# Node sums of a graph layer by TensorE on turned input tiles, in place of VectorE's weighted reductions

### What does this kernel compute?

```python
HW = h @ W
row, col = (edge_index[0], edge_index[1])
s = HW @ a[:OUT_F, 0]
t = HW @ a[OUT_F:, 0]
e = jax.nn.leaky_relu(s[row] + t[col], negative_slope=ALPHA)
m = jax.ops.segment_max(e, row, num_segments=N_NODES)
ex = jnp.exp(e - m[row])
den = jax.ops.segment_sum(ex, row, num_segments=N_NODES)
att = ex / den[row]
agg = jax.ops.segment_sum(att[:, None] * h[col], row, num_segments=N_NODES)
```

### What was edited?

VectorE's `node_sum` and the spread of `wa` are gone. For each of the ten tiles of `x`, TensorE turns the four 125 x 128 parts into a side bank, ScalarE copies the bank to `turned_in`, and two chunks later TensorE multiplies the four turned parts by the two columns of `wa`, into columns 500 and up of a side bank, which no other use of that bank touches. After the last product ScalarE copies the ten pairs of columns to `st`; TensorE's next side-bank work waits for that. The order of the side banks' uses is changed to match. The buffer `wab` is gone, `weighed` has moved to another region, `turned_in` has its place, and there is a semaphore `st_summed`. The diff without these declarations:

```diff
@@ -111,13 +111,14 @@
 
 
 ROUNDS = ((0, 4), (4, 8), (8, J))
-SPREAD_AT = (15, 16)
-SUM_AT = 26
+X_AT = (32, 34, 37, 39, 42, 49, 51, 54, 56, 59)
+BEHIND = 2
+SLOPES_AT = 66
 TURN_AT = tuple((BLOCK_DONE[b] + 8, BLOCK_DONE[b] + 9, BLOCK_DONE[b] + 11) for b in range(J - 1))
 T_ROW_AT = (70, 72, 74)
 S_ROW_AT = (87, 89, 91)
 SIDES = [use for _, use in sorted(
-    [(k, ("w", i)) for i, k in enumerate(SPREAD_AT)] +
+    [(k, ("x", j)) for j, k in enumerate(X_AT)] +
     [(k, ("turn", b, r)) for b in range(J - 1) for r, k in enumerate(TURN_AT[b])] +
     [(k, ("t_row", r)) for r, k in enumerate(T_ROW_AT)] + [(k, ("s_row", r)) for r, k in enumerate(S_ROW_AT)])]
 SIDES += [("z_row", r) for r in range(len(ROUNDS))]
...
@@ -133,6 +134,16 @@
     return 6 + SIDES.index(use) % 2
 
 
+
+
+def st_place(j):
+
+    before = [i for i in range(j) if side_bank("x", i) == side_bank("x", j)]
+    return side_bank("x", j), 4 * P + 2 * len(before)
+
+
+ST_RUNS = [(min(run), len(run)) for run in
+           [[j for j in range(J) if side_bank("x", j) == 6 + i] for i in range(2)]]
 
 
 def at_least(eng, sem, value):
...
@@ -662,10 +673,11 @@
             act.activation(ones_r[:, :], ones[:, :], ACT.Copy).then_inc(consts_v, 1)
             act.activation(twice_r[:, :], ident[:, :], ACT.Copy, scale=2.0).then_inc(consts_v, 1)
 
-            def take_weights(i):
-
-                act.wait_ge(side_ready, side("w", i) + 1)
-                act.activation(wab[:, i, :], ps[0:P, side_bank("w", i), :], ACT.Copy).then_inc(side_taken, 1)
+            def take_turned_in(j):
+
+                act.wait_ge(side_ready, side("x", j) + 1)
+                act.activation(turned_in[:, j % 2, 0:FT * P], ps[:, side_bank("x", j), 0:FT * P],
+                               ACT.Copy).then_inc(side_taken, 1)
 
             def take_row(name, r, row, done):
 
...
@@ -696,8 +708,14 @@
             for k in range(TIMELINE + 1):
                 if k in BLOCK_DONE[:J - 1]:
                     take_block(BLOCK_DONE.index(k))
-                if k in SPREAD_AT:
-                    take_weights(SPREAD_AT.index(k))
+                if k in X_AT:
+                    take_turned_in(X_AT.index(k))
+                if k == X_AT[-1] + BEHIND:
+                    act.wait_ge(st_summed, 1)
+                    for j in range(J):
+                        bank, at = st_place(j)
+                        last = act.activation(st[:, :, j], ps[0:P, bank, at:at + 2], ACT.Copy)
+                    last.then_inc(st_ready, 1)
                 if k in T_ROW_AT:
                     take_row("t_row", T_ROW_AT.index(k), t_b, t_row_ready)
                 if k in S_ROW_AT:
...
@@ -1062,17 +1080,6 @@
                                          scale=1.0, scalar=0.0, op0=ALU.mult, op1=ALU.add,
                                          accum_out=wa[:, i, t:t + 1]).then_inc(wa_ready, 1)
 
-            def node_sum(n):
-
-                i, j = 1 - n // J, n % J
-                if n == 0:
-                    dve.wait_ge(x_in, 16 * len(BANDS))
-                    dve.wait_ge(side_taken, side("w", 1) + 1)
-                at_least(dve, st_ready, n - 1)
-                dve.tensor_tensor_reduce(out=weighed[0:P, n % 2, :], in0=x_f[:, j, :], in1=wab[:, i, :],
-                                         scale=1.0, scalar=0.0, op0=ALU.mult, op1=ALU.add,
-                                         accum_out=st[:, i, j:j + 1]).then_inc(st_ready, 1)
-
             def onehot_src(k):
                 dve.tensor_scalar(oh_one[:, :], iota[:, 0:128], ec[:, 0, bass.ds(k, 1)], None, ALU.is_equal)
 
...
@@ -1099,13 +1106,11 @@
                     stray_edges()
                 if WEIGH_AT <= k < WEIGH_AT + 2 * FT:
                     weight_sum(k - WEIGH_AT)
-                if SUM_AT <= k < SUM_AT + 4 * J and (k - SUM_AT) % 2 == 0:
-                    node_sum((k - SUM_AT) // 2)
                 if k == 10:
                     dve.wait_ge(viol_sum, 1)
                     dve.tensor_scalar(flag[:, :], ps[0:1, 3, 0:1], 1.0, None, ALU.min).then_inc(flag_ready, 1)
-                if k == SUM_AT + 2 * J:
-                    dve.wait_ge(st_ready, J)
+                if k == SLOPES_AT:
+                    dve.wait_ge(st_ready, 1)
                     dve.tensor_scalar(tl[:, :], st[:, 1, :], SLOPE, None, ALU.mult).then_inc(slopes, 1)
                 for g, (at, apart, rows) in enumerate(LARGEST_AT):
                     if at <= k < at + apart * rows and (k - at) % apart == 0:
...
@@ -1557,13 +1562,23 @@
 
                 at_least(pe, side_taken, side(*use) - 1)
 
-            def spread_weights(i):
-
-                side_free("w", i)
-                pe.wait_ge(wa_ready, (i + 1) * FT)
-                for t in range(FT):
-                    last = spread(pe, ps[0:P, side_bank("w", i), t * 128:(t + 1) * 128], wa[:, i, t:t + 1], 128)
+            def turn_in(j):
+
+                side_free("x", j)
+                for u in range(FT):
+                    last = pe.transpose(ps[:, side_bank("x", j), u * P:(u + 1) * P],
+                                        x_f[:, j, u * 128:(u + 1) * 128], ident[0:P, 0:P])
                 last.then_inc(side_ready, 1)
+
+            def weigh_in(j):
+
+                bank, at = st_place(j)
+                pe.wait_ge(side_taken, side("x", j) + 1)
+                for u in range(FT):
+                    last = pe.matmul(ps[0:P, bank, at:at + 2], turned_in[:, j % 2, u * P:(u + 1) * P], wa[:, :, u],
+                                     start=u == 0, stop=u == FT - 1)
+                if j == J - 1:
+                    last.then_inc(st_summed, 1)
 
             def spread_round(name, r, column):
 
...
@@ -1601,22 +1616,28 @@
                     pe.wait_ge(viol_step, 4)
                     pe.matmul(ps[0:1, 3, 0:1], viol[:, 1:2], ones[0:P, 0:1], start=True, stop=True)\
                       .then_inc(viol_sum, 1)
-                if k in SPREAD_AT:
-                    if k == SPREAD_AT[0]:
+                if k in X_AT:
+                    if k == X_AT[0]:
                         pe.wait_ge(edges_ready, 1)
-                    spread_weights(SPREAD_AT.index(k))
+                        pe.wait_ge(x_in, 16 * len(BANDS))
+                        pe.wait_ge(wa_ready, 2 * FT)
+                    turn_in(X_AT.index(k))
+                if k - BEHIND in X_AT:
+                    weigh_in(X_AT.index(k - BEHIND))
                 if k in T_ROW_AT:
                     if k == T_ROW_AT[0]:
-                        pe.wait_ge(st_ready, J)
+                        pe.wait_ge(st_ready, 1)
                     spread_round("t_row", T_ROW_AT.index(k), lambda j: st[:, 1, j:j + 1])
                 if k in S_ROW_AT:
                     if k == S_ROW_AT[0]:
-                        pe.wait_ge(st_ready, 2 * J)
+                        pe.wait_ge(st_ready, 1)
                     spread_round("s_row", S_ROW_AT.index(k), lambda j: st[:, 0, j:j + 1])
                 for b in range(J - 1):
                     if k in TURN_AT[b]:
                         r = TURN_AT[b].index(k)
                         side_free("turn", b, r)
+                        if k >= X_AT[-1] + BEHIND:
+                            pe.wait_ge(st_ready, 1)
                         if r == 0:
                             pe.wait_ge(fast.staged, b + 1)
                         turn_round_h(pe, side_bank("turn", b, r), r).then_inc(side_ready, 1)
```

More of the change, by code:

```diff
@@ L219, in gnn_kernel @@
         bsc = keep("bsc", [128, FT, 2], F32)
-        (e_i, e_f, a_row, crc) = region(
+        (e_i, e_f, a_row, weighed, crc) = region(
             "place_0", 25088,
             [("e_i", [EROWS, 2, EH * P], I32), ("e_f", [EROWS, 2, EH * P], F32),
-             ("a_row", [1, 2 * F], F32)],
+             ("a_row", [1, 2 * F], F32), ("weighed", [128, 2, F], F32)],
             [("crc", [P, J, NP], U16)])
@@ L258, in gnn_kernel @@
             [("hh", [128, FT, W], R32), ("hl", [128, FT, W], R32)])
-        (w_st, weighed, gap, pen, x_hl, raw2, base2, base3, raw3, wh1, wl0, x1_parts) = region(
+        (w_st, turned_in, gap, pen, x_hl, raw2, base2, base3, raw3, wh1, wl0, x1_parts) = region(
             "place_5", 40960,
-            [("w_st", [128, FT, F], F32), ("weighed", [128, 2, F], F32), ("gap", [128, 896], F32),
+            [("w_st", [128, FT, F], F32), ("turned_in", [128, 2, F], F32), ("gap", [128, 896], F32),
              ("pen", [P, J, PENW], BF16)],
@@ L267, in gnn_kernel @@
             [("x1_parts", [P, 2, 2, HALF, F], R32)])
-        (key, key_all, hi_of, start_of, off_start, viol, wab, t_b, covered, agg, zt) = region(
+        (key, key_all, hi_of, start_of, off_start, viol, t_b, covered, agg, zt) = region(
             "place_6", 20096,
             [("key", [P, KC], F32), ("key_all", [P, KC], F32), ("hi_of", [P, KC], F32),
-             ("start_of", [P, KC], F32), ("off_start", [P, KC], F32), ("viol", [P, 4], F32), ("wab", [P, 2, F], F32),
-             ("t_b", [P, NP], F32), ("covered", [P, 2, HW], F32)],
```

(2 more changed lines are left out.)

### What did one profiled run look like?

How to read it: one execution, slowest core, us unless ns; L and a number is a source line. 1 busy time by engine, 2 the same in 40 slices (tenths; PEclk the granted TensorE clock), 3 DMA queues, 4 the chain that set the end, 5 groups by cost and what they waited for, 6 DMA issues and landing times.

```text
span 605.3 us, 7894 instructions
## 1 busy us (share of the span) xinstructions
PE 548.5 (91%) x2819; PEld 465.5 (77%) x2819; DVE 464.1 (77%) x887; ACT 397.8 (66%) x574; POOL 9.2 (2%) x29
## 2 busy tenths in 40 slices
PE   5778874989999999999999999999999989999992
PEld 2647763979998777777778777777788889999991
DVE  6899998687776689999998899899788372202265
ACT  1355877566676988897777888897983374335353
POOL 3000000000000000000000000000000020000000
PEclk9778996899999999999999999999999999999996
DMA  8200002500006200000000310000002200000005
GB/s 235 17 0 2 2 2 99 214 1 2 0 2 234 79 1 0 1 0 2 1 1 1 139 36 0 2 0 2 0 1 69 70 2 0 2 0 1 1 0 170
DMA packets 12429, 21.03 MB, mean 35 GB/s; under 512 B 2550, under 2 KB 5792, under 8 KB 12389
## 3 DMA queue, kind: packets, MB, share of 16 engines
q1 hardware_dynamic: 12389, 20.51, 10.8%
HBM read 17.95 MB, written 2.56 MB: 34 GB/s over the span
## 4 chain that ended last, share of the span: by engine, by line
PE 60%; DVE 27%; ACT 6%; issue 3%; DMA 2%; ACTq 0%; SPq 0%; DVEq 0%
PE ps L1742 8%; PE ps L1744 8%; PE ps L1743 8%; DVE oh_key L1091 4%; PE ps L1777 4%; PE ps L1778 4%; PE ps L1718 4%; PE ps L1720 4%; PE ps L1719 3%; DVE duo L1275 3%; PE ps L1690 3%; PE ps L1790 3%; PE ps L1792 3%; PE ps L1791 3%; DVE bl L1309 3%
## 5 line engine op out<-in xcount | busy, mean ns | idle before, releaser
L1742 PE MATMUL ps<-wh,bh 128*125 128x512 f32 x360 | 147.6, 410 | 6.3 <-DVE wl L1299 5.2
L1744 PE MATMUL ps<-wh,bl 128*125 128x512 f32 x360 | 142.2, 395 | 0.0
L1743 PE MATMUL ps<-wl,bh 128*125 128x512 f32 x360 | 141.7, 394 | 0.0
L1742 PEld LDWEIGHTS ps<-wh,bh 128*125 128x125 f32 x360 | 66.9, 186 | 27.7 <-DVE wl L1299 12.7
L1744 PEld LDWEIGHTS ps<-wh,bl 128*125 128x125 f32 x360 | 66.8, 186 | 16.8
L1743 PEld LDWEIGHTS ps<-wl,bh 128*125 128x125 f32 x360 | 67.0, 186 | 13.7
L1590 PE MATMUL ps<-oh_key,oh_src 125*128 125x230 f16 (+24 forms) x315 | 54.0, 290 | 10.8 <-DVE oh_key L1091 10.7
L1309 DVE TENSOR_TENSOR bl<-duo,bh 128x1250 fp32r<-128x1250 f32 x36 | 52.4, 1457 | 10.7 <-ACT bh L843 10.5
L1590 PEld LDWEIGHTS ps<-oh_key,oh_src 125*128 125x128 f16 x315 | 35.7, 151 | 23.0 <-DVE oh_key L1091 18.4
L843 ACT ACTIVATE bh<-duo 128x1250 fp32r<-128x1250 f32 x36 | 44.9, 1247 | 8.2 <-DVE duo L1294 7.1
L1275 DVE TENSOR_TENSOR duo<-duo,clip_b 128x1250 f32<-128x1250 f32 x32 | 46.6, 1456 | 2.7 <-ACT duo L826 2.7
(11 more groups left out here) (189 smaller groups left out, 1075.9 us busy)
## 6 DMA issues: line engine op xcount, KB each, us to landing
raw<-in_L_gnn_spline_w SPq DMA_DIRECT2D x5, 2048.0 KB, 7.9
x_f<-in_x SPq DMA_DIRECT2D x1, 2240.0 KB
out<-x_f SPq DMA_DIRECT2D x4, 448.0 KB
base<-in_L_gnn_base_w SPq DMA_DIRECT2D x6, 256.0 KB, 9.0
w_st<-in_L_gnn_W SPq DMA_DIRECT2D x1, 1024.0 KB, 6.5
w1f<-in_L_gnn_W SPq DMA_DIRECT2D x1, 1024.0 KB, 5.2
w2f<-in_L_gnn_W SPq DMA_DIRECT2D x1, 1024.0 KB, 5.3
out<-x_f SPq DMA_DIRECT2D x2, 224.0 KB
```

What stands on the lines that cost most here:

```text
L1742: pe.matmul(o, high, wh[q % 2][:, :], start=start, stop=False)
L1743: pe.matmul(o, high, wl[q % 2][:, :], start=False, stop=False)
L1744: last = pe.matmul(o, low, wh[q % 2][:, :], start=False, stop=stop)
```

### How long did it take before?

| what | value |
|---|---|
| median of 3 runs | 606.13 us (604.92 to 606.15) |
| the profiled execution, its time | 607.12 us |
| the profiled execution, its span | 605.3 us |
| TensorE busy | 548.5 us, 91% |
| VectorE busy | 464.1 us, 77% |
| ScalarE busy | 397.8 us, 66% |
| one-hot codes, L1091, 170 instructions | 44.1 us, 307 ns each |
| TensorE waited for them between 26 and 98 us | 8.4 us in 20 times |

### What was predicted before the run?

TensorE was to replace VectorE as the bound between 26 and 51 us, 32.5 us in place of 25; +7.5 - 5 - 2.2 = +0.3 us, plus 1.5 us for products, likeliest 607.5 us, 601 to 613 in 8 of 10 cases.

### Did it help?

Run time went up by 1.8%.

The changed kernel takes 616.56 us (median of 6 runs, 615.36 to 618.73) against 605.65 us (6 runs, 604.65 to 606.94): ratio 1.018, 95% interval 1.0165 to 1.0195, so about 11 us slower. The profiled execution has a span of 613.5 us, 8.2 us more than the one before (605.3 us).

The account below looks back on a forecast made before the run.

Parts of the forecast that it names:

- what VectorE gives back: Changed kernel, VectorE: running up to sixteen chunks ahead, it gives back about 5 us of its one-hots.
- +9.0 us was forecast for the stretch: 26 to 51 us: TensorE's work and waits make 32.5 us in place of 25, +7.5, and products add 1.5 us.
- -2.2 us ahead of it: Ahead of the first node sum: VectorE no longer waits for the spreads, 2.2 us.
- the price of a product: TensorE, 26 to 51 us: 40 transposes and 40 two-column products at 0.13 us each, 10.4 us.
- a little more than a spread: TensorE's products: a weight load for two columns each costs a little more than a spread, so +1.5 us.
- the leaving spreads: TensorE, 26 to 51 us: the weight spreads that leave give back 2.1 us at least.
- with the clock full: TensorE, 26 to 51 us: its work as the bound takes about 26 us with the clock full.
- the two waits behind the block copies: Chunks 36 and 53: block copies on ScalarE precede a turned tile's copy, stalling TensorE about 1.8 us, twice.
- The ten small copies: Chunk 61: TensorE waits for all ten small ScalarE copies, about 0.29 us each, 2.9 us.
- the waits came to 4.0 us in place of 6.5: TensorE's waits for ScalarE at chunks 36, 53 and 61: together 6.5 us.

### Why was the prediction wrong?

Forecast were 607.5 us with a range of 601 to 613; measured were 616.56. The direction most favoured (slower, at 0.45 against 0.37 for faster) was right, which with such chances says little; the size was not right, and the range missed.

**The main cause.** The kernel is 10.9 us slower because TensorE, which now bounds the stretch from 27 to 57 us, got the 40 two-column products on its path, and ran part of them and of the work between them at half clock. With only one product of each four, and all transposes, copies and waits as in the change, the kernel took 603.81 us, 12.75 us less (9.8 to 12.2 us by the ratios). With all products, but the clock kept full, it took 609.52 us (ratio 1.0081), still 4 to 5 us more than the kernel before. With VectorE's node sums cut to 8 columns and nothing added to TensorE it took 596.34 us: the relief was worth 9.4 us, and the additions cost some 20 us.

**Step that failed: what VectorE gives back.** The prediction took off 5 us, as VectorE would run up to sixteen chunks ahead. Nothing came back: the change was 9.2 us behind when 70 chunks were counted and 9.3 us behind at the end of the stage. In the forecast's own terms this is the largest single miss: +9.0 us was forecast for the stretch (the 1.5 us for the products with it) and 11.9 us measured from block 1 to block 3, -2.2 us ahead of it and -2.6 measured, -5 us behind it and nothing measured. VectorE had its lead already in the kernel before: between 48 and 67.5 us it waited twice, 1.2 us in all, for TensorE to use its one-hots. From the copy of block 3 to the end of the counting stage took 46.1 us before, in the change, with narrow node sums and with the waits filled (45.2 us with one product of four): once VectorE is ahead, more lead buys next to nothing. In the change VectorE also stood still for 13.1 us at chunk 66, where it needs the node sums, but with that need moved to chunk 105 this part took 46.1 us again, and the kernel 614.03 us (ratio 1.0126, interval 1.0099 to 1.0153), no clear gain over the changed kernel's repeat (1.0141). That TensorE and ScalarE set the pace there is argued, not tested.

**Step that failed: the price of a product.** The prediction read a row of eight float32 matmuls of 125 columns in 1.03 us as eight spreads, 0.13 us each, and priced 80 transposes and products at that, 10.4 us. The row is four spreads, as the profile has two instructions for each float32 matmul. The 40 transposes are one instruction each and took 0.42 us for four, about 4 us in all at full clock; the 40 products are 80 instructions at 0.10 to 0.11 us, 8 to 9 us at full clock. In the trace, part of it at half clock, both together are 19.0 us busy (12.1 and 6.9), nearly twice the forecast; from start to start, without the overlap of neighbours, about 16 us. The added 1.5 us for "a little more than a spread" did not cover it. The prediction also took the leaving spreads, 2.1 us, off the work of 26 to 51 us; in the kernel before they had run between 21 and 25.3 us, ahead of that stretch.

**Step that failed: "with the clock full".** In the changed kernel TensorE ran at half speed (1.2 in place of 2.4 GHz) from about 37 to 43 us and from about 50.5 to 60.5 us, both times a few us behind a wait of 1.5 to 1.6 us for ScalarE. With those two waits filled by matmuls that nobody reads, the granted clock was 1.00 from 31 to 61 us and the kernel took 609.52 us, 3.6 to 6.0 us less by the ratios (6.3 us in the traces); two of its six runs, at a lower mean clock, took 612.7 to 612.9 us. The Trainium skill, in "TensorE: Matmul & The Clock Gate", section "What's actually happening", says that a gate sets the array's clock by how busy it has been of late, and the trace of that run agrees. What exactly lets the clock fall stays open: with one product of four a wait of 1.91 us, and with two block copies later on ScalarE one of 1.58 us, were followed by full clock. The kernel before had half clock too (stretch, length, busy time and instructions of TensorE, its weight loads, VectorE, ScalarE and GpSimd, granted clock, DMA):

```profile
34.00:37.40 3.40, 2.61 (x11) 1.11 (x10) 3.40 (x11) 1.98 (x2) 0.00 (x0) 0.50 0.00 0
...
46.00:50.70 4.70, 3.98 (x26) 2.71 (x25) 4.70 (x18) 1.55 (x3) 0.00 (x0) 0.64 0.00 0
```

There VectorE was busy all the time (3.40 of 3.40 us, 4.70 of 4.70), and TensorE waited for its one-hots and had time to spare. Once TensorE bounds, half clock is paid for.

**What was right.** That VectorE bounded the stretch and TensorE would; that the change is ahead at the start (2.2 us forecast, 2.6 us at the copy of block 1); the two waits behind the block copies (1.8 us each forecast, 1.60 and 1.51 measured). The ten small copies were priced at 2.9 us; they took 0.76 us in all, an error to the good side, and TensorE's wait for them 0.89 us. So the waits came to 4.0 us in place of 6.5, which hid a part of the two misses in the stretch.

**How the sum stands now.** Against the kernel with narrow node sums, about 20 us: products 8 to 9 us and transposes 4 us at full clock, half clock 4 to 6 us, waits on ScalarE 3.1 us and 0.9 us, less about 4 us for the spreads of `wa`, which that kernel still has. That gives 16 to 19 us; this split is argued from the prices, only the products' share, the half clock and the relief were measured by a run each. The rest of about 1 to 4 us is open. So is whether another order on ScalarE can avoid the waits: with the block copies moved later by some chunks, waits of 1.58 and 1.29 us came back elsewhere, and the runs spread from 609.91 to 617.15 us.

### What carries over to other kernels?

Price a small matmul from start to start of neighbours in the timeline, and count instructions per matmul of the program: a float32 product pays for two weight loads, whatever few columns it moves. Before work goes from a full engine to one that seems to have room, take the work away alone (here 9.4 us) and hold that against the price on the receiver. And on a TensorE that has become the bound, look for waits of one or two us: where the clock falls behind them, that may cost more than they do, and work that nobody reads, put into the wait, can be worth its price.

### What was not expected of the hardware?

- A float32 product of a 128x125 weight with two columns costs as much as one of 125 columns with a 125x125 weight: two halves of 0.10 to 0.11 us at full clock in both cases.
- In the changed kernel a wait of 1.60 us was followed by half clock for about 6 us and one of 1.51 us by about 10 us; with 14 halves of unused matmuls in each the traced clock stayed at 1.00. Yet waits of 1.91 and 1.58 us in two other kernels were followed by full clock.
- Ten ScalarE copies of 125x2 took 0.76 us in a row, where copies of 500 columns took 0.66 us each.
